# Third buffers for the fp32 one-hots and the sums of two edge stages, a new place for the one-hots, and six dummy products a turn

## The chip, the cores and the metric

The kernel runs on one core of one Trainium2 chip. The metric is the device time of one execution in microseconds, the median of several runs. A core has five engines with queues of their own: TensorE (PE in the profile, its weight loads PEld), VectorE (DVE), ScalarE (ACT), GpSimd (POOL) and SyncE (SP). They meet through semaphores.

## What is computed

A graph network layer on 6250 nodes of 256 features and 100000 edges, sorted by destination: two graph attention convolutions one after the other, beside them a linear attention over all nodes, and then a mixture of 16 experts. The edge part of a convolution, which the change is about:

```
h = (x @ W).reshape(-1, H, C)
e = leaky_relu(alpha_s[src] + alpha_d[dst], 0.2)
ex = exp(e - m[dst])
out = segment_sum(h[src] * ex, dst) / segment_sum(ex, dst)
x  = x + gat2(relu(gat1(xn))) + linear_attention(xn)
x  = x + experts(layernorm(x))
```

Any upper bound may stand for `m` (it cancels); the kernel keeps such a bound for each node.

## The kernel before, in words

The program is a row of stages with a barrier between them. The function `gat_edges` makes two of them, the edge stages: the first (`attention` set) carries the linear attention and the next projection along, the second the mixing and the gate logits. Each goes through 98 chunks of 1024 edges, 8 groups of 128, and through 49 tiles of 128 nodes beside them, a tile's step every second turn. `passes` is read from the data; one pass is enough here.

For a chunk the engines do this. POOL gathers the 1024 source rows of 260 values from the table in HBM, eight indirect DMAs (L929), into one of three buffers `G`, once the sum of the chunk three before is announced (`added`). VectorE makes the transposed bf16 one-hots and the table of the two destination tiles (`one_hot`, L969, L612 and L613). TensorE multiplies them: eight small products into `psD` (`targets`, L1203). VectorE reads `psD` (L977) and makes the logits (L980 to L982), ScalarE takes the exponentials, one copy to `G`, one to `psW` in PSUM (L1110, L1111). VectorE multiplies the gathered rows by them (`edge_scale`, L993). VectorE also makes the fp32 one-hots `hotf` (`placed`, L986). TensorE multiplies `hotf` and `G`, 16 products of 128x128 on 260 columns, into a bank of `psA` (`add`, L1211). VectorE adds the bank to the accumulators of two tiles (`gain`, L1001 twice).

`chunks` lays these steps out as a software pipeline. In turn n an engine runs each of its steps in the written order, a step of offset o for chunk n - o, in a loop of six turns. A step of a tile runs in every second turn. VectorE's order in the first edge stage is logits (1), one-hot (-1), `keys` (6, by tile, even turns), scale (1), `placed` (0), `gain` (3), `denominators` and `sums` (5, by tile, odd turns). TensorE's is targets (1), add (2), and by tile project (8), fin_turn (7), dots (7), values (3, L1219), keys (4, L1225). L1225 waits for what VectorE's `keys` (L1035) of the same turn signals. In the second edge stage VectorE has `scales` in the place of `keys`, before the scale, and `stats` and `with_beta` last; TensorE has `mix`, `gates` and `fin_turn`.

There are two buffers of `hotf` and two banks of `psA`. So `placed` of chunk g waits for the sum of g - 2, and the sum of g for the `gain` of g - 2. The queues of SP bring the indices (after the logits of three chunks before) and the codes (after the one-hot of two before).

Of the kernel before, what the change touches and what calls it, by code (L numbers as in the profile page):

```python
# [23 lines left out]
ds = bass.ds  # L24
# [106 lines left out]
def later(i, n):  # L131

    return not isinstance(i, int) or i >= n
# [627 lines left out]
def gat_edges(nc, layer, srcp, table, codes_d, partition, iota, acc, own, peak, parts, windows, attention, last, sem):  # L761
# [5 lines left out]
    with ExitStack() as ctx:  # L767
# [12 lines left out]
        mark = sb("mark", [P, 1])  # L780
        hotf = sb("hotf", [P, 2, KT, P])
        hotT = sb("hotT", [P, 2, KT, P], BF16)
# [6 lines left out]
        rden = sb("rden", [P, H])  # L789
        psD = pb("psD_e", [P, 2 * KT, 3, H])  # L790
        psW = pb("psW_e", [P, KT * H])
        psA = pb("psA_e", [P, 2, 512])
        if attention:
            xnT_d, eps, wkvT, wq, woutT, zmix, sq, ks, vs, xnT, dotsT, mixM = attention
            a, table_out, ident, dtab, wext, scratch = last
            ss = sb("ss", [P, 3, 2 * MH])
            rkv = sb("rkv", [P, MH])
            psKV = pb("psKV", [P, 2, MI])
            psM = pb("psM", [P, 512])
            psF = pb("psF", [P, 512])  # L800
            hidden, hidT = scratch[:, 0:C], scratch[:, C:2 * C].rearrange("p (k f) -> p k f", k=2)
            bias = scratch[:, 2 * C:2 * C + 2]
        else:
            a, xnT_d, xf_d, moe_d, ident, ones, eps, mixM, pair_hot, extra, w1, weights_in, scratch = last
            psY = pb("psY", [P, 512])
            psX = pb("psX2", [P, 512])
            psG = pb("psG", [P, 512])
            taken = [0]

            def part(n):  # L810
                taken[0] += n
                return scratch[:, taken[0] - n:taken[0]]
            x = [part(C) for b in range(SLOTS)]
            xnT = [part(C) for b in range(SLOTS)]
            hidden, xf, xfT, beta, gate = part(C), part(C), part(C), part(C), part(2 * NX).rearrange("p (k e) -> p k e", k=2)
            bias = part(2 * C)
            gbias = part(NX)
            logits = part(NT * NX).rearrange("p (t e) -> p t e", e=NX)
            st, mv, rs = part(6), part(2), part(3)
            masked = hotf[:].rearrange("p q k f -> p (q k f)")[:, 0:NT * NX].rearrange("p (t e) -> p t e", e=NX)  # L820
            number_i = sb("number_i", [P, NX], I32)
            number = sb("number", [P, NX])
            top = sb("top", [P, NT, 2])
            which = sb("which", [P, NT, 2])
            gap = sb("gap", [P, NT])
            one = sb("one", [P, NT])
# [118 lines left out]
        def _(dve):  # L945
            dve.sem_inc(s["logits"], SLOTS)
            dve.sem_inc(s["target_read"], 1)
            dve.sem_inc(s["acc"], 4)
            dve.sem_inc(s["hotT"], 2)
# [24 lines left out]
            def edge_logits(g, c, q, par, use):  # L974
                logit.at(g * 2)
                dve.wait_ge(s["targets"], g + 1)
                dve.tensor_reduce(both[:], psD[:].rearrange("p k c h -> p k h c"), AX.X, ALU.add).then_inc(s["target_read"], 1)  # L977
                dve.wait_ge(s["target_read"], g + 2)
                dve.wait_ge(s[f"g_in{q}"], 16 * KT * use + 16 * KT)
                logit.link(dve.tensor_tensor(z[:], target, G[:, q, :, C:GW], ALU.add))  # L980
                logit.link(dve.scalar_tensor_tensor(z[:], z[:], SLOPE, z[:], ALU.mult, ALU.max))
                dve.tensor_tensor(t[:], z[:], maximum, ALU.subtract).then_inc(s["logits"], 1)  # L982

            def placed(g, c, q, par, use):
                dve.wait_ge(s["added"], g + SLOTS - 1)
                dve.tensor_tensor(hotf[:, par, :, :], iota[:].rearrange("p (k f) -> p k f", k=1).to_broadcast([P, KT, P]),  # L986
                                  code_r[:, ds(c * KT, KT)].rearrange("p (k f) -> p k f", f=1).to_broadcast([P, KT, P]), ALU.is_equal).then_inc(s["hotf"], 1)
# [7 lines left out]
            def gain(g, c, q, par, use):  # L995
                first = dve.value_load(window_tile[0:1, ds(c, 1)], min_val=0, max_val=NT)
                dve.wait_ge(s["added"], g + 1 + SLOTS)
                for half_of, mask in enumerate((lower, upper)):
                    dve.wait_ge(s["acc"], g * 2 + 4)
                    into = acc[:, ds(first + half_of, 1), :].rearrange("p o f -> p (o f)")  # L1000
                    dve.scalar_tensor_tensor(into, psA[:, par, 0:GW], mask[:, ds(c, 1)], into, ALU.mult, ALU.add).then_inc(s["acc"], 1)  # L1001

            def denominators(t, i, b, use):

                dve.wait_ge(s["hidden"], t + 1)
                if attention:
                    dve.wait_ge(s["out"], t * 2 + 2)
                hold(dve, s["acc"], t * 4 + (8 if isinstance(i, int) and i == NT - 1 else 10), s["tick"])
                d = dest_of(dve, i)
                dve.reciprocal(rden[:], acc[:, ds(d, 1), C:GW].rearrange("p o h -> p (o h)")).then_inc(s["rden"], 1)  # L1010

            def next_pass(r):

                dve.wait_ge(s["acc"], r * (2 * NC) + 2 * NC + 4)
                dve.tensor_scalar(code_r[:], code_r[:], -SPREAD, None, ALU.add).then_inc(s["pass"], 1)
# [7 lines left out]
            if attention:  # L1023
# [15 lines left out]
                dve.sem_inc(s["ks"], 1)  # L1039
                rounds = chunks(dve, both_new(dve), next_pass, (1, edge_logits), (-1, one_hot), (6, keys, True), (1, edge_scale), (0, placed), (3, gain), (5, denominators, True), (5, sums, True))  # L1040

# [9 lines left out]
            else:  # L1051
# [22 lines left out]
                dve.memset(acc[:, NT + 2, :], 4.0).then_inc(s["yb"], 1)  # L1074
                rounds = chunks(dve, both_new(dve), next_pass, (1, edge_logits), (-1, one_hot), (8, scales, True), (1, edge_scale), (0, placed), (3, gain), (5, denominators, True), (7, stats, True), (7, with_beta, True))

# [117 lines left out]
        def _(pe):  # L1194
# [3 lines left out]
            def targets(g, c, q, par, use):  # L1198
                pe.wait_ge(s["dwin"], g + 1)
                pe.wait_ge(s["hotT"], g + 3)  # L1200
                pe.wait_ge(s["target_read"], g + 1)
                for k in range(KT):
                    ins = pe.matmul(psD[:, 2 * k:2 * k + 2, :, :].rearrange("p g c h -> p (g c h)"), hotT[:, par, k, :], dwin[:, q, :], start=True, stop=True)  # L1203
                ins.then_inc(s["targets"], 1)

            def add(g, c, q, par, use):
# [3 lines left out]
                for k in range(KT):  # L1210
                    ins = pe.matmul(psA[:, par, 0:GW], hotf[:, par, k, :], G[:, q, k, :], start=(k == 0), stop=(k == KT - 1))  # L1211
                ins.then_inc(s["added"], 1)

            if attention:
# [37 lines left out]
                pe.sem_inc(s["projected"], 1)  # L1252
                chunks(pe, nothing, nothing, (1, targets), (2, add), (8, project, True), (7, fin_turn, True), (7, dots, True), (3, values, True), (4, keys, True))

# [9 lines left out]
            else:  # L1264
# [26 lines left out]
                pe.wait_ge(s["bias"], 1)  # L1291
                chunks(pe, nothing, nothing, (1, targets), (2, add), (7, mix, True), (12, gates, True), (10, fin_turn, True))

# [465 lines left out]
```

## Time and profile before

| | us |
|---|---|
| median of 3 runs | 3329.04 |
| lowest, highest | 3324.0, 3333.7 |
| profiled execution | 3333.91 |
| its span | 3332.3 |

| engine | busy us | share |
|---|---|---|
| PE | 2101.5 | 63% |
| POOL | 1903.4 | 57% |
| DVE | 1849.8 | 56% |
| ACT | 936.1 | 28% |

The two edge stages take most of the time: the gathers of the first run from 209 us on, and the sums of the second end at 2706 us. Busy times of TensorE are modelled at their ends. The idle time of an engine tells only something where that engine is what others wait for, so the profile is read here by asking of each engine what ended its waits.

### The profile page before, as it was taken

The page shows a single profiled execution, that of the slowest core. Times are in us where ns is not written, and L with a number is a line of the kernel's source. Part 1 is how long each engine was busy: PE and PEld are TensorE (multiplying, and loading weights), DVE is VectorE, ACT ScalarE, POOL GpSimd, SP SyncE. Part 2 cuts the span into 40 slices and gives each one's busy share as a digit, 9 for nine tenths or more (in the row PEclk, how much of TensorE's full clock was granted, in tenths as well). Part 3 has the DMA queues.
Part 4 walks back from the last instruction along what each step waited for, and adds up shares of the span by engine and source line. Part 5 has one row for each costly group of instructions (what it writes and reads, how often), then busy time and mean ns, then how long its engine had stood idle before and what let it go on. Part 6 is the DMA issues. An engine that isn't in the chain of part 4 may idle for free. (4 is left out here: it accounts for less than half of the span.)

```text
span 3332.3 us, 51016 instructions
## 1 busy us (share of the span) xinstructions
PE 2101.5 (63%) x10263; PEld 1622.0 (49%) x10264; DVE 1849.8 (56%) x4382; ACT 936.1 (28%) x2254; POOL 1903.4 (57%) x1918
## 2 busy tenths in 40 slices
PE   0635666666766666644555455566655656999996
PEld 0423444444444444423444344444444545999984
DVE  4655565565655556654555555555555546555555
ACT  0511222222322223220222222222222223444445
POOL 0246666666666666626666666666666621666663
PEclk9967888888888888877777677777777768999998
DMA  2634444444444444434544444444544415555555
GB/s 55 193 104 111 117 120 116 120 117 115 125 118 117 119 119 121 110 127 117 137 129 124 131 127 126 125 129 127 136 127 125 136 51 152 102 100 105 102 96 166
DMA packets 273929, 399.38 MB, mean 120 GB/s; under 512 B 90592, under 2 KB 187255, under 8 KB 273849
## 3 DMA queue, kind: packets, MB, share of 16 engines
q0 software_dynamic: 101728, 251.76, 30.5%
q1 hardware_dynamic: 131417, 104.31, 11.7%
q10 hardware_dynamic: 40720, 42.61, 3.8%
q8 instruction: 21, 0.34, 0.0%
q14 instruction: 43, 0.35, 0.0%
HBM read 344.28 MB, written 54.62 MB: 120 GB/s over the span
## 5 line engine op out<-in xcount | busy, mean ns | idle before, releaser
L929 POOL DMA_INDIRECT gathered<-table,idx x1568 | 1552.4, 990 | 885.9 <-issue 458.7
L1211 PE MATMUL psA_e<-gathered,hotf 128*128 128x260 f32 x3136 | 948.9, 468 | 527.6 <-DVE acc L1001 326.2
L1211 PEld LDWEIGHTS psA_e<-gathered,hotf 128*128 128x128 f32 x3136 | 726.6, 238 | 689.2 <-DVE acc L1001 339.4
L993 DVE TENSOR_TENSOR gathered<-gathered,psW_e 128x2048 f32<-128x2048 f32 x196 | 446.7, 2279 | 0.9 <-ACT psW_e L1111 0.8
L977 DVE TENSOR_REDUCE both_e<-psD_e 128x64 f32<-128x192 f32 x196 | 68.6, 350 | 565.1 <-DMA xnT_d<-xnT 554.9
L1110 ACT ACTIVATE gathered<-t_e 128x32 f32<-128x32 f32 x196 | 45.0, 230 | 1017.2 <-DVE t_e L982 757.4
L986 DVE TENSOR_TENSOR hotf<-iota,code_r 128x1024 f32<-128x1024 bf16 x196 | 239.5, 1222 | 148.2 <-remote 99.7
L1622 POOL DMA_INDIRECT moe_d<-xscaled,xtarget x113 | 179.2, 1586 | 127.3 <-DVE xtarget L1566 51.1
L1594 PEld LDWEIGHTS xpsH<-xxT,w1e 128*128 128x128 f32 x1808 | 221.3, 193 | 6.2 <-ACT xxT L1523 0.4
L1603 PE MATMUL xpsO<-w,hidT 128*128 x904 | 218.8, 385 | 8.2 <-DVE hidT L1555 6.9
L1594 PE MATMUL xpsH<-xxT,w1e 128*128 128x128 f32 x1808 | 222.1, 276 | 0.0
L1219 PE MATMUL psKV<-w 128*128 128x512 f32 x196 | 134.4, 824 | 138.5 <-ACT w L1130 96.3
L1203 PEld LDWEIGHTS psD_e<-dwin,hotT 128*128 128x128 bf16 x1568 | 70.2, 100 | 263.9 <-issue 229.6
L1203 PE MATMUL psD_e<-dwin,hotT 128*128 128x24 bf16 x1568 | 72.4, 176 | 175.4 <-DVE both_e L977 91.3
L1603 PEld LDWEIGHTS xpsO<-w,hidT 128*128 128x128 f32 x904 | 163.9, 191 | 33.4 <-issue 15.1
L1555 DVE TENSOR_SCALAR hidT<-xpsH,b1T 128x128 f32<-128x128 f32 x452 | 127.2, 344 | 94.8 <-issue 44.7
L1225 PE MATMUL psKV<-w 128*128 128x512 f32 x196 | 105.6, 665 | 87.9 <-DVE w L1035 73.4
L1219 PEld LDWEIGHTS psKV<-w 128*128 128x128 f32 x196 | 44.7, 252 | 189.8 <-ACT w L1130 104.9
L1613 POOL DMA_INDIRECT xx<-xf_d,xsource x113 | 111.4, 986 | 40.9 <-issue 33.6
L1529 ACT ACTIVATE w1e<-w 128x1024 f32 x113 | 119.5, 1057 | 49.0 <-issue 33.2
L1110 ACT ACT_TABLE_LOAD x95 | 121.9, 1283 | 11.5 <-issue 8.3
L1165 ACT ACTIVATE w<-w,eps 128x1 f32<-128x1 f32 x49 | 14.5, 295 | 365.4 <-issue 217.0
(309 smaller groups left out, 2856.9 us busy)
## 6 DMA issues: line engine op xcount, KB each, us to landing
codes<-codes_d SPq DMA_DIRECT2D x196, 256.0 KB
gathered<-table,idx POOLq DMA_INDIRECT x1568
w<-in_L_ffn_w ACTq DMA_DIRECT2D x8, 2048.0 KB
xb<-in_L_ffn_b SPq DMA_DIRECT2D x113, 128.0 KB
w<-xnT_d SPq DMA_DIRECT2D x98, 128.0 KB
table<-acc POOLq DMA_DIRECT2D x49, 130.0 KB, 2.7
table<-acc ACTq DMA_DIRECT2D x49, 130.0 KB
xnT_d<-xnT ACTq DMA_DIRECT2D x49, 128.0 KB, 1.9
```

What stands on the lines that cost most here:

```text
L929: pool.indirect_dma_start(out=G[:, q, k, :], out_offset=None, in_=table, in_offset=bass.IndirectOffsetOnAxis(ap=idx[:, q, k:k + 1], axis=0 ...
L986: dve.tensor_tensor(hotf[:, par, :, :], iota[:].rearrange("p (k f) -> p k f", k=1).to_broadcast([P, KT, P]), code_r[:, ds(c * KT, KT)].rea ...
L993: dve.tensor_tensor(f, f, w, ALU.mult).then_inc(s["scaled"], 1)
L1110: act.activation(G[:, q, :, C:GW], t[:], ACT.Exp).then_inc(s["weights"], 1)
L1203: ins = pe.matmul(psD[:, 2 * k:2 * k + 2, :, :].rearrange("p g c h -> p (g c h)"), hotT[:, par, k, :], dwin[:, q, :], start=True, stop=True)
L1211: ins = pe.matmul(psA[:, par, 0:GW], hotf[:, par, k, :], G[:, q, k, :], start=(k == 0), stop=(k == KT - 1))
L1219: ins = pe.matmul(psKV[:, 1, :], xnT[b][:, kc * P:(kc + 1) * P], wkvT[:, kc, 1, :], start=(kc == 0), stop=(kc == 1))
L1529: act.activation(w1e[:, q % 2, :, :].rearrange("p k f -> p (k f)"), w1[:, ds(e, 1), :, :].rearrange("p o k f -> p (o k f)"), ACT.Copy).the ...
L1555: dve.tensor_scalar(hidT[:, q % 2, k * P:(k + 1) * P], psH[:, q % 2, k * P:(k + 1) * P], b1T[:, ds(e, 1), k:k + 1].rearrange("p o k -> p ( ...
L1594: ins = pe.matmul(psH[:, q % 2, k * P:(k + 1) * P], w1e[:, q % 2, kc, k * P:(k + 1) * P], xT[:, q % 2, kc, :], start=(kc == 0), stop=(kc = ...
L1603: ins = pe.matmul(psO[:, q % 2, 0:C], hidT[:, q % 2, k * P:(k + 1) * P], w2[:, ds(e, 1), k, :].rearrange("p o f -> p (o f)"), start=(k == ...
L1622: pool.indirect_dma_start(out=moe_d, out_offset=bass.IndirectOffsetOnAxis(ap=target[:, q % 2:q % 2 + 1], axis=0), in_=scaled[:, q % 2, :], ...
```

## The change

Both edge stages are changed, by the same function.

- `hotf` gets three buffers and `psA` three banks, and they are used by chunk modulo three. So that PSUM's eight banks are enough, `psD` and `psW` share one bank in the first edge stage, and there `targets` also waits until the previous chunk has been scaled.
- `placed` waits for the sum three chunks back, and `add` for the `gain` three back, where it was two.
- VectorE's order is now logits, `placed` of the same chunk (it was one chunk ahead), scale, one-hot, `gain`; in the first edge stage `keys` comes after that, in the second `scales` stays before the scale.
- TensorE has a new step `busy` at the head of each turn: six bf16 products of 128x128 on 512 columns of data that is there already, into the bank of `psA` that the next sum will overwrite. It waits for the `gain` that has freed this bank.

```diff
-        hotf = sb("hotf", [P, 2, KT, P])
+        hotf = sb("hotf", [P, SLOTS, KT, P])
-        psA = pb("psA_e", [P, 2, 512])
+        psA = pb("psA_e", [P, SLOTS, 512])
         if attention:
+            psDW = pb("psDW_e", [P, 512])
+            psD, psW = psDW[:, 0:6 * KT * H].rearrange("p (k c h) -> p k c h", c=3, h=H), psDW[:, 256:256 + KT * H]
...
-            dve.sem_inc(s["acc"], 4)
+            dve.sem_inc(s["acc"], 2 * SLOTS)
...
             def placed(g, c, q, par, use):
-                dve.wait_ge(s["added"], g + SLOTS - 1)
-                dve.tensor_tensor(hotf[:, par, :, :], iota[:].rearrange("p (k f) -> p k f", k=1).to_broadcast([P, KT, P]),
+                dve.wait_ge(s["added"], g + 1)
+                dve.tensor_tensor(hotf[:, q, :, :], iota[:].rearrange("p (k f) -> p k f", k=1).to_broadcast([P, KT, P]),
...
-                    dve.wait_ge(s["acc"], g * 2 + 4)
+                    dve.wait_ge(s["acc"], g * 2 + 2 * SLOTS)
...
-                rounds = chunks(dve, both_new(dve), next_pass, (1, edge_logits), (-1, one_hot), (6, keys, True), (1, edge_scale), (0, placed), (3, gain), (5, denominators, True), (5, sums, True))
+                rounds = chunks(dve, both_new(dve), next_pass, (1, edge_logits), (1, placed), (1, edge_scale), (-1, one_hot), (3, gain), (6, keys, True), (5, denominators, True), (5, sums, True))
...
-                rounds = chunks(dve, both_new(dve), next_pass, (1, edge_logits), (-1, one_hot), (8, scales, True), (1, edge_scale), (0, placed), (3, gain), (5, denominators, True), (7, stats, True), (7, with_beta, True))
+                rounds = chunks(dve, both_new(dve), next_pass, (1, edge_logits), (1, placed), (8, scales, True), (1, edge_scale), (-1, one_hot), (3, gain), (5, denominators, True), (7, stats, True), (7, with_beta, True))
...
                 pe.wait_ge(s["target_read"], g + 1)
+                if attention and later(c, 1):
+                    pe.wait_ge(s["scaled"], g)
...
-                    ins = pe.matmul(psA[:, par, 0:GW], hotf[:, par, k, :], G[:, q, k, :], start=(k == 0), stop=(k == KT - 1))
+                    ins = pe.matmul(psA[:, q, 0:GW], hotf[:, q, k, :], G[:, q, k, :], start=(k == 0), stop=(k == KT - 1))
                 ins.then_inc(s["added"], 1)
+
+            def busy(g, c, q, par, use):
+
+                pe.wait_ge(s["acc"], g * 2 + 2)
+                for k in range(6):
+                    pe.matmul(psA[:, q, :], parts[:].rearrange("p t c h -> p (t c h)")[:, 512:512 + P], parts[:].rearrange("p t c h -> p (t c h)")[:, 0:512], start=True, stop=True)
...
-                chunks(pe, nothing, nothing, (1, targets), (2, add), (8, project, True), (7, fin_turn, True), (7, dots, True), (3, values, True), (4, keys, True))
+                chunks(pe, nothing, nothing, (2, busy), (1, targets), (2, add), (8, project, True), (7, fin_turn, True), (7, dots, True), (3, values, True), (4, keys, True))
...
-                chunks(pe, nothing, nothing, (1, targets), (2, add), (7, mix, True), (12, gates, True), (10, fin_turn, True))
+                chunks(pe, nothing, nothing, (2, busy), (1, targets), (2, add), (7, mix, True), (12, gates, True), (10, fin_turn, True))
```

## Rows read from the trace of the kernel before

**Rows 1.** The page's parts 1 and 2: engines' busy time, and clock in 40 slices.
```profile
PE 2101.5 (63%) x10263; PEld 1622.0 (49%) x10264; DVE 1849.8 (56%) x4382; ACT 936.1 (28%) x2254; POOL 1903.4 (57%) x1918
...
PEclk9967888888888888877777677777777768999998
```

**Rows 2.** Groups by line (busy us, mean ns, idle before and releasers), 300:1400 then 1560:2660.
```profile
L929 POOL DMA_INDIRECT gathered<-table,idx x714 | 699.1, 979 | 406.4 <-issue 202.0 <-remote 160.6 <-PE psA_e L1211 43.8
...
L929 POOL DMA_INDIRECT gathered<-table,idx x711 | 702.4, 988 | 398.0 <-issue 208.7 <-remote 121.6 <-PE psA_e L1211 67.6
L1211 PE MATMUL psA_e<-gathered,hotf 128*128 128x260 f32 x1425 | 466.6, 498 | 336.8 <-DVE acc L1001 197.2 <-issue 125.5 <-DVE hotf L986 14.1
```

**Rows 3.** The same groups over the whole span.
```profile
L929 POOL DMA_INDIRECT gathered<-table,idx x1568 | 1552.4, 990 | 885.9 <-issue 458.7 <-remote 296.6 <-PE psA_e L1211 118.6
...
L986 DVE TENSOR_TENSOR hotf<-iota,code_r 128x1024 f32<-128x1024 bf16 x196 | 239.5, 1222 | 148.2 <-remote 99.7 <-PE psA_e L1211 27.2 <-issue 21.1
...
L977 DVE TENSOR_REDUCE both_e<-psD_e 128x64 f32<-128x192 f32 x196 | 68.6, 350 | 565.1 <-DMA xnT_d<-xnT 554.9 <-issue 9.5 <-PE psD_e L1203 0.8
```

**Rows 4.** Timeline of the first edge stage: start us, us, engine and line, idle before.
```profile
816.34 0.35 PE L1203 MATMUL psD_e<-dwin,hotT 128*128 128x24 bf16 x8
...
830.31 0.36 DVE L977 TENSOR_REDUCE both_e<-psD_e 128x64 f32<-128x192 f32 x1 [11.73 <-DMA xnT_d<-xnT]
...
836.69 0.35 PE L1203 MATMUL psD_e<-dwin,hotT 128*128 128x24 bf16 x8
...
837.33 3.77 PE L1211 MATMUL psA_e<-gathered,hotf 128*128 128x260 f32 x16 [0.29 <-issue]
...
839.57 0.35 DVE L977 TENSOR_REDUCE both_e<-psD_e 128x64 f32<-128x192 f32 x1
```

**Rows 5.** Timeline of POOL, 780:860: gathers with over 0.31 us idle before them.
```profile
807.02 1.38 POOL L929 DMA_INDIRECT gathered<-table,idx  x1 [2.53 <-remote]
...
831.26 0.94 POOL L929 DMA_INDIRECT gathered<-table,idx  x1 [3.93 <-remote]
843.83 0.94 POOL L929 DMA_INDIRECT gathered<-table,idx  x1 [2.77 <-remote]
856.22 1.38 POOL L929 DMA_INDIRECT gathered<-table,idx  x1 [2.68 <-PE psA_e L1211]
```

**Rows 6.** Timeline of the second edge stage.
```profile
2022.18 0.36 DVE L977 TENSOR_REDUCE both_e<-psD_e 128x64 f32<-128x192 f32 x1 [11.84 <-DMA xnT_d<-xnT]
```

**Rows 7.** Groups over the whole span: the keys product, its loads, the bf16 loads.
```profile
L1225 PE MATMUL psKV<-w 128*128 128x512 f32 x196 | 105.6, 665 | 87.9 <-DVE w L1035 73.4
...
L1225 PEld LDWEIGHTS psKV<-w 128*128 128x128 f32 x196 | 35.7, 201 | 133.6 <-DVE w L1035 90.5 <-issue 43.0
...
L1203 PEld LDWEIGHTS psD_e<-dwin,hotT 128*128 128x128 bf16 x1568 | 70.2, 100 | 263.9 <-issue 229.6
```

**Rows 8.** Timeline: an odd turn's values product and sums, then an even turn.
```profile
833.45 3.40 PE L1219 MATMUL psKV<-w 128*128 128x512 f32 x4 [8.24 <-ACT w L1130]
...
838.47 1.19 DVE L1026 TENSOR_REDUCE ss<-w 128x16 f32<-128x1024 f32 x1
...
843.71 0.69 DVE L1035 TENSOR_TENSOR w<-psKV,rkv 128x512 f32<-128x512 f32 x1
...
844.32 2.28 DVE L993 TENSOR_TENSOR gathered<-gathered,psW_e 128x2048 f32<-128x2048 f32 x1
844.45 1.98 PE L1225 MATMUL psKV<-w 128*128 128x512 f32 x4 [2.46 <-DVE w L1035]
...
846.27 0.35 PE L1203 MATMUL psD_e<-dwin,hotT 128*128 128x24 bf16 x8
...
848.58 5.46 PE L1211 MATMUL psA_e<-gathered,hotf 128*128 128x260 f32 x16 [1.95 <-DVE acc L1001]
```

**Rows 9.** Windows of 1560:2660 and 3000:3100: busy of each engine, granted clock, DMA.
```profile
1560.00:2660.00 1100.00, 632.70 (x2831) 492.80 (x2830) 601.21 (x1237) 242.57 (x611) 702.33 (x711) 0.75 0.47 129
...
3000.00:3100.00 100.00, 98.82 (x681) 92.18 (x680) 54.02 (x242) 49.37 (x81) 67.83 (x54) 1.00 0.59 104
```

More of the change, by code:

```diff
@@ L789, in gat_edges @@
         rden = sb("rden", [P, H])
-        psD = pb("psD_e", [P, 2 * KT, 3, H])
-        psW = pb("psW_e", [P, KT * H])
-        psA = pb("psA_e", [P, 2, 512])
+        psA = pb("psA_e", [P, SLOTS, 512])
         if attention:
@@ L804, in gat_edges @@
             a, xnT_d, xf_d, moe_d, ident, ones, eps, mixM, pair_hot, extra, w1, weights_in, scratch = last
+            psD = pb("psD_e", [P, 2 * KT, 3, H])
+            psW = pb("psW_e", [P, KT * H])
             psY = pb("psY", [P, 512])
@@ L976, in edge_logits @@
                 dve.wait_ge(s["targets"], g + 1)
-                dve.tensor_reduce(both[:], psD[:].rearrange("p k c h -> p k h c"), AX.X, ALU.add).then_inc(s["target_read"], 1)
+                dve.tensor_reduce(both[:], (psD if attention else psD[:]).rearrange("p k c h -> p k h c"), AX.X, ALU.add).then_inc(s["target_read"], 1)
                 dve.wait_ge(s["target_read"], g + 2)
@@ L998, in gain @@
                 for half_of, mask in enumerate((lower, upper)):
-                    dve.wait_ge(s["acc"], g * 2 + 4)
+                    dve.wait_ge(s["acc"], g * 2 + 2 * SLOTS)
                     into = acc[:, ds(first + half_of, 1), :].rearrange("p o f -> p (o f)")
-                    dve.scalar_tensor_tensor(into, psA[:, par, 0:GW], mask[:, ds(c, 1)], into, ALU.mult, ALU.add).then_inc(s["acc"], 1)
+                    dve.scalar_tensor_tensor(into, psA[:, q, 0:GW], mask[:, ds(c, 1)], into, ALU.mult, ALU.add).then_inc(s["acc"], 1)
             def denominators(t, i, b, use):
@@ L1007, in denominators @@
                     dve.wait_ge(s["out"], t * 2 + 2)
-                hold(dve, s["acc"], t * 4 + (8 if isinstance(i, int) and i == NT - 1 else 10), s["tick"])
+                hold(dve, s["acc"], t * 4 + (4 if isinstance(i, int) and i == NT - 1 else 6) + 2 * SLOTS, s["tick"])
                 d = dest_of(dve, i)
@@ L1012, in next_pass @@
             def next_pass(r):
-                dve.wait_ge(s["acc"], r * (2 * NC) + 2 * NC + 4)
+                dve.wait_ge(s["acc"], r * (2 * NC) + 2 * NC + 2 * SLOTS)
                 dve.tensor_scalar(code_r[:], code_r[:], -SPREAD, None, ALU.add).then_inc(s["pass"], 1)
```

## The prediction

> **What bounds the kernel now.** I began with the page: no engine is full, POOL is busy for 57% of the span and PE for 63%, and TensorE's granted clock is near 0.8 through the middle [rows 1]. That middle is the two edge stages, about 1215 us each, 98 chunks each. The grouped lines of 1100 us out of each stage say who works there: 714 gathers of L929 in the first and 711 in the second, that is 89 chunks in 1100 us, or 12.33 and 12.38 us a chunk [rows 2]. A gather takes 0.98 us; POOL's issue time between gathers is 202.0 / 714 = 0.28 us, so the eight of a chunk need about 10.1 us, plus 0.3 between chunks. POOL cannot do a chunk in less than about 10.4. The other 1.95 us are pauses: 160.6 + 43.8 us in the first window, 121.6 + 67.6 in the second. Over the whole kernel they are 296.6 + 118.6 = 415 us [rows 3]. This is all that the change can win here.
>
> What does POOL wait for? A gather into one of the three buffers waits until the sum of the chunk three before (L1211) is announced. The timeline shows something odd about that announcement. The products of chunk 48's targets begin at 816.34 and take 0.35 us, and VectorE, whose next instruction needs nothing else, reads them only at 830.31 after 11.73 us idle [rows 4]. The sum that begins at 837.33 and takes 3.77 us ends at 841.10, and POOL, done shortly after, restarts at 843.83 after a pause of 2.77. But a target product at 836.69 is read without a wait at 839.57. Read against POOL's restarts [rows 5], the pattern is this: what TensorE finishes in the first 6 us or so after POOL restarts is seen at once; what it finishes later is seen only once POOL has stopped, 2 to 3 us after its last gather. I call this the late signal. It repeats through both stages (554.9 us of idle time before L977 in all [rows 3]; in the second stage the read at 2022.18 is one [rows 6]). Its cause isn't shown by this trace. The wait is labelled with a DMA of an earlier stage, which can't be meant.
> The Trainium skill (Perfetto Trace Analysis, Tensor Engine Instruction) says that a product's end in a profile is computed, and that its semaphore follows only when PSUM has acknowledged the write. No row here shows that acknowledgement.
>
> So POOL runs through one or two chunks and then must stop so that signals get through. The restarts at 807.02, 831.26, 843.83 and 856.22 give 24.24, 12.57 and 12.39 us: two chunks, one, one, 49.2 us for four [rows 5]. A pair costs 12.12 a chunk, a single 12.4 to 12.6.
>
> **Part one: third buffers, placed moved.** Before, `placed` of turn n waits for the sum of chunk n-2, and stands in front of `gain`; the next sum waits for that `gain`. Thus one late sum blocks the following one; L986 stands idle for 99.7 us before it, the labels call it remote [rows 3]. After it, `placed` waits for the sum three back, and the sum for a `gain` one older. Two sums can be finished while the signals are held, and both are seen at the next stop: the next run of POOL is a pair. VectorE does the same work in another order. After the logits came one-hot and, in even turns, `keys`, then L993, L986 and `gain`; now L986, 1.22 us, alone stands between the logits and L993, and hides the exponentials. In the second stage nothing follows that could hold TensorE, so I expect pairs: 12.12 instead of 12.38 - 0.25 x 97 chunks = **-24 us**.
>
> **Part two: what the new order delays in the first stage.** `keys` (L1035) now stands behind one-hot and `gain`. TensorE's keys product (L1225) waits for it, 73.4 us of products and 90.5 of their weight loads already [rows 7]. TensorE is in order, and behind L1225 are queued the dummies, the next targets and the next sum. Before, in rows 8: L1035 at 843.71, then L993 at 844.32, L1225 at 844.45 beside it, targets at 846.27 and the sum at 848.58, right after `gain`. L1225 and the targets were covered by L993. The logits of that turn begin at 839.57 [rows 4], so all of VectorE's work up to the sum's start is 848.58 - 839.57 = 9.0 us. In the new order the same instructions end with `keys`: it is ready at 9.0. Then L1225 2.0 (up to 3.4, as L1219 at the low clock), dummies 1.5, targets 0.4: the next targets are ready at 12.9 after the logits began, where they came at 846.27 - 839.57 = 6.7. The odd turn takes VectorE 839.57 - 830.31 = 9.3 us [rows 4], `sums` (1.19) in it. So two chunks need 9.3 + 12.9 = 22.2 us on a loop that runs through both engines, up to 25 at the low clock. That alone is under the 24.8 of two singles; but the targets now end 9 us after a restart, past the 6, and are held to the next stop. Following four chunks through by this rule I get cycles near 12.4, 13.8, 12.4 and 13.6, a mean of 13.05, an estimate. (13.05 - 12.33) x 97 = **+70 us**. The ends: 0 if the targets still slip in early, +120 (13.6 a chunk) if every product runs at the low clock.
>
> The added wait of `targets` for `scaled` (first stage; both results share a bank) has L993 of the previous chunk in front of it. What is queued behind is that chunk's own sum, which needs L993 anyway; it starts 0.4 to 0.6 us later. This is in the 13.05.
>
> **Part three: the dummies.** 6 x 196 products, 128x128 on 512 columns of bf16, at the head of each turn. The trace has none. From below: the L1203 products, bf16 on 24 columns, 8 in 0.35 us, so 0.26 us for six. From above: fp32 on 512 columns, L1219's four in 3.40 us at the low clock, 5.1 us for six. Nearest is fp32 on the same 512 columns, halved for the type, as a bf16 weight load is 0.100 us against 0.201 [rows 7]: half of L1225's 1.98 for four is 1.5 for six, of L1219's 3.40 it is 2.6 [rows 8]. I take 1.5 in the loop above and keep 0.26 and 5.1 for the range. Their wait is for a `gain` three chunks back, long past. In the second stage they fall in TensorE's idle time (336.8 us before L1211 in 1100 [rows 2]); in the first they stand behind L1225, in the loop above.
> The Trainium skill (TensorE: Matmul & The Clock Gate, "Wait — 56ns, not 53.3ns?") gives columns over 2.4 GHz plus 2.5 ns, and columns over 1.2 GHz when cold. By that six cost 1.3 or 2.6 us, an estimate, and the sum stays.
> What they may give back is clock: 16 products of a sum take 3.77 us at full clock and 5.46 when part of them is at 1.2 GHz [rows 4, 8]; the granted share in the second stage is 0.75 [rows 9]. But a sum then ends at 9 instead of 10.5 after a restart, in both cases past the 6 us. So I book nothing.
>
> **The sum.** The profiled execution is 3333.9 us with a span of 3332.3; 3333.9 + 70 - 24 = 3380. The median is 4.9 below the profiled execution, so 3375.
>
> **Rivals.**
> A. Pairs in both stages: the first stage's loop of 22.2 us is under a pair's 24.2, and if the targets escape the hold, POOL runs in pairs: -0.21 x 97 and -0.25 x 97, -45, 3284. For it: old pairs exist in both stages. Against it: the 9 us.
> B. Nothing changes in the pattern; the held signals set the stops as before: 3329, within 10.
> C. The pauses go. If the hold came of TensorE standing idle, dummies would end it, and POOL would run at 10.4: -1.95 x 195 = -380, 2949; with runs of three, a third of that, 3200. Against it: sums were held while TensorE was working without a break (837.33 to 841.10).
> D. Slower by more: the low clock keeps the first stage's loop at 13.6 (+120), and in the second the dummies, 2.6 us behind each late `mix`, cost the pairs and 0.4 a chunk (+39): 3488. It decides where TensorE's path per two chunks exceeds POOL's 24.8.
> E. A warm clock in both stages. The mechanism is that dummies fill the idle time so that all fp32 products run at 2.4 GHz: L1225 or L1219 1.9 instead of 3.4, sums 3.77 instead of 5.46; the first stage's loop is 3 us shorter per pair of turns, which takes back its +70, and 3333.9 - 24 - 4.9 = 3305 is left. The Trainium skill (TensorE: Matmul & The Clock Gate, "What's actually happening") says that idleness drops the clock and work restores it; by that rule, the trace agrees that the clock is 0.75 in the second stage, with idle time, and 1.00 in the dense experts' stage [rows 9].
>
> **How the numbers follow.** Forecast 0.40 (3375, its own range 3345 to 3410). A 0.20, B 0.12, C 0.08, D 0.12, E 0.08. A measurement here can tell about 0.3%, 10 us. Faster: A, C, E = 0.36 and a little of B, 0.37. Same: most of B and the lower edge of the forecast, 0.13. Slower: 0.50. For 8 in 10 the range leaves out C and most of D: 3255 to 3450.
>
> **What would show it.** Gathers' pauses (remote and L1211) in the second window near 165 us instead of 189, with restarts 24 us apart; in the first above 240, with L977 or L1211 behind L1225. L986 without idle time. L1225's wait for L1035 well above 73.4. The granted clock hardly higher in the first. I am wrong if the late signals no longer come in bursts after POOL's stops, if restarts are 24 us apart in the first stage, or if a sum in an odd turn starts within 3 us of L993's end.

## The result, and the profile after

| | before | after |
|---|---|---|
| median, us | 3332.23 (10 runs) | 3375.47 (10 runs) |
| lowest to highest | 3324.0 to 3351.87 | 3368.32 to 3381.41 |
| span of the profiled execution | 3332.3 | 3374.7 |
| first edge stage, first gather to last sum's end | 1223.9 | 1281.0 |
| second edge stage, the same | 1223.1 | 1211.3 |

The changed kernel takes 1.0127 of the time before, 95% interval 1.0108 to 1.0146: 43 us more. The stages' times are from the first and last row of their gathers and sums in the timelines. The first stage lost 57.1 us, the second won 11.8.

The page of the changed kernel, parts 1 and 2 (as [rows 1]):

```profile
PE 2340.6 (69%) x11341; PEld 1686.2 (50%) x11440; DVE 1824.3 (54%) x4382; ACT 935.7 (28%) x2254; POOL 1919.8 (57%) x1918
...
PEclk9967888888888888886877778787877777999998
```

TensorE is busy for 239 us more, and its granted clock has hardly moved in the first stage (0.84 over 300 to 1400 us, where it was 0.85). The groups by line, 300 to 1400 us (as the first of [rows 2]; the sum is now L1215, the dummies L1222, keys' product L1235, `placed` L988):

```profile
L931 POOL DMA_INDIRECT gathered<-table,idx x681 | 670.5, 985 | 430.5 <-issue 194.0 <-PE psA_e L1215 119.4 <-remote 117.1
...
L1235 PE MATMUL psKV<-w 128*128 128x512 f32 x172 | 160.6, 1089 | 279.2 <-DVE w L1037 211.7 <-issue 67.5
L1222 PE MATMUL psA_e<-parts 128*128 128x512 bf16 x468 | 137.4, 435 | 3.2 <-issue 0.8 <-DVE acc L1003 0.2
...
L988 DVE TENSOR_TENSOR hotf<-iota,code_r 128x1024 f32<-128x1024 bf16 x85 | 104.2, 1226 | 0.0
```

POOL's pauses in the first window grew from 204.4 to 119.4 + 117.1 = 236.5 us, for 681 gathers instead of 714 (above 240 was forecast, so this just missed). TensorE stands before keys' product for 211.7 us on VectorE's L1037, over the whole kernel for 228.7 where it was 73.4 [rows 7]. The dummies' wait costs nothing (0.2 us on L1003), and `placed` has no idle time left. In the second stage, 1600 to 2700 us, the pauses fell from 189.2 [rows 2] to 143.1 + 23.8 = 166.9 us:

```profile
L931 POOL DMA_INDIRECT gathered<-table,idx x718 | 722.2, 1006 | 378.8 <-issue 211.7 <-remote 143.1 <-PE psA_e L1215 23.8
```

Now an even turn of the first stage, the one with `keys`, and the start of the odd one behind it, from the timeline of the changed kernel (columns as in [rows 4]):

```profile
759.98 0.36 DVE L979 TENSOR_REDUCE both_e<-psDW_e 128x64 f32<-128x192 f32 x1 [3.15 <-DMA xnT_d<-xnT]
...
762.22 2.28 DVE L995 TENSOR_TENSOR gathered<-gathered,psDW_e 128x2048 f32<-128x2048 f32 x1
...
766.66 0.48 DVE L1003 SCALAR_TENSOR_TENSOR acc<-psA_e,upper,acc 128x260 f32 x1
...
767.62 0.69 DVE L1037 TENSOR_TENSOR w<-psKV,rkv 128x512 f32<-128x512 f32 x1
768.37 3.78 PE L1235 MATMUL psKV<-w 128*128 128x512 f32 x4 [7.41 <-DVE w L1037]
...
771.94 1.80 PE L1222 MATMUL psA_e<-parts 128*128 128x512 bf16 x6
773.58 0.35 PE L1207 MATMUL psDW_e<-dwin,hotT 128*128 128x24 bf16 x8
773.79 3.75 PE L1215 MATMUL psA_e<-gathered,hotf 128*128 128x260 f32 x16
773.97 0.36 DVE L979 TENSOR_REDUCE both_e<-psDW_e 128x64 f32<-128x192 f32 x1 [5.66 <-PE psDW_e L1207]
...
778.37 0.94 POOL L931 DMA_INDIRECT gathered<-table,idx  x1 [7.66 <-PE psA_e L1215]
```

The chunk is scaled at 764.50, and its sum starts at 773.79, 9.3 us later, though the scaled rows were the last thing it needed. TensorE's queue is why: keys' product waits for `keys` behind one-hot and `gain`, runs at the low clock (granted 0.50; 3.78 us where 1.98 is a quick one [rows 8]; TensorE had stood still for 7.41), then come dummies, targets and sum. It takes 3.4 to 3.8 us in 46 of the 49 turns with `keys`, where it did so in 5 before. The next targets end 773.93 - 759.98 = 13.95 us after the logits began. Over chunks 4 to 93 this stretch has a mean of 14.13 us, and that of the odd turns 7.58: 21.7 us of work for two chunks, worked out from the starts and ends of these rows. Before they were 6.52 and 7.25. The rest of the cycle are the times until VectorE reads the targets, 2.45 us after the odd and 1.52 after the even turn's stretch: 25.7 us from the logits of one chunk to those of the second after it. POOL's restarts show how that is paid, in single chunks with a long pause now and then (8 of 83 pauses of that stage are over 5 us long, counting those at a chunk's start); the restarts around these rows, beside the one at 778.37 above:

```profile
748.50 0.94 POOL L931 DMA_INDIRECT gathered<-table,idx  x1 [3.90 <-remote]
...
760.92 0.95 POOL L931 DMA_INDIRECT gathered<-table,idx  x1 [2.71 <-PE psA_e L1215]
...
790.87 0.95 POOL L931 DMA_INDIRECT gathered<-table,idx  x1 [2.29 <-remote]
...
803.30 0.94 POOL L931 DMA_INDIRECT gathered<-table,idx  x1 [2.73 <-PE psA_e L1215]
...
815.81 0.94 POOL L931 DMA_INDIRECT gathered<-table,idx  x1 [2.49 <-remote]
```

### The profile page after: what moved, and what is told of

The parts are those of the page before. It is cut to its first block and busy times, and to the rows that moved or that the text cites. A ratio compares the mean times of both kernels' runs of the same rounds, so it can differ in the third digit from the quotient of the medians.

```text
span 3374.7 us, 53242 instructions
## 1 busy us (share of the span) xinstructions
PE 2340.6 (69%) x11341; PEld 1686.2 (50%) x11440; DVE 1824.3 (54%) x4382; ACT 935.7 (28%) x2254; POOL 1919.8 (57%) x1918
## 5 line engine op out<-in xcount | busy, mean ns | idle before, releaser
L1215 PE MATMUL psA_e<-gathered,hotf 128*128 128x260 f32 x3136 | 859.5, 431 | 205.9 <-issue 205.5
L1215 PEld LDWEIGHTS psA_e<-gathered,hotf 128*128 128x128 f32 x3136 | 656.5, 215 | 336.9 <-issue 226.9
L1235 PE MATMUL psKV<-w 128*128 128x512 f32 x196 | 177.4, 1058 | 296.3 <-DVE w L1037 228.7
L1222 PE MATMUL psA_e<-parts 128*128 128x512 bf16 x1078 | 319.3, 430 | 54.5 <-issue 48.5
L1222 PEld LDWEIGHTS psA_e<-parts 128*128 128x128 bf16 x1176 | 128.3, 110 | 276.0 <-issue 199.6
L979 DVE TENSOR_REDUCE both_e<-psDW_e 128x64 f32<-128x192 f32 x98 | 34.7, 354 | 391.1 <-PE psDW_e L1207 191.2
L988 DVE TENSOR_TENSOR hotf<-iota,code_r 128x1024 f32<-128x1024 bf16 x196 | 240.2, 1226 | 0.0
L1235 PEld LDWEIGHTS psKV<-w 128*128 128x128 f32 x196 | 56.1, 315 | 365.3 <-DVE w L1037 244.2
L995 DVE TENSOR_TENSOR gathered<-gathered,psW_e 128x2048 f32<-128x2048 f32 x98 | 223.4, 2279 | 0.0
L995 DVE TENSOR_TENSOR gathered<-gathered,psDW_e 128x2048 f32<-128x2048 f32 x98 | 223.3, 2279 | 0.0
L1003 DVE SCALAR_TENSOR_TENSOR acc<-psA_e,lower,acc 128x260 f32 x196 | 95.7, 488 | 172.9 <-issue 136.8
L979 DVE TENSOR_REDUCE both_e<-psD_e 128x64 f32<-128x192 f32 x98 | 34.4, 351 | 217.3 <-DMA xnT_d<-xnT 205.3
L1229 PE MATMUL psKV<-w 128*128 128x512 f32 x196 | 108.2, 681 | 48.5 <-issue 27.2
```

Source lines behind the costliest of these rows:

```text
L988: dve.tensor_tensor(hotf[:, q, :, :], iota[:].rearrange("p (k f) -> p k f", k=1).to_broadcast([P, KT, P]), code_r[:, ds(c * KT, KT)].rearr ...
L995: dve.tensor_tensor(f, f, w, ALU.mult).then_inc(s["scaled"], 1)
L1215: ins = pe.matmul(psA[:, q, 0:GW], hotf[:, q, k, :], G[:, q, k, :], start=(k == 0), stop=(k == KT - 1))
L1222: pe.matmul(psA[:, q, :], parts[:].rearrange("p t c h -> p (t c h)")[:, 512:512 + P], parts[:].rearrange("p t c h -> p (t c h)")[:, 0:512] ...
L1229: ins = pe.matmul(psKV[:, 1, :], xnT[b][:, kc * P:(kc + 1) * P], wkvT[:, kc, 1, :], start=(kc == 0), stop=(kc == 1))
L1235: ins = pe.matmul(psKV[:, 0, :], xnT[b][:, kc * P:(kc + 1) * P], wkvT[:, kc, 0, :], start=(kc == 0), stop=(kc == 1))
```

## The experiments

The runs were made on several chips, on which the kernel before took 3330 (e1 to e4), 3301 (e5 to e8), 3304 (e9 to e11) and 3302 us (e12). So versions are compared by their ratio to the kernel before on the same chip.

### e1: the changed kernel without dummies

```diff
-                chunks(pe, nothing, nothing, (2, busy), (1, targets), (2, add), ...
+                chunks(pe, nothing, nothing, (1, targets), (2, add), ...
```

> The changed kernel (3375) without the six dummy products, in both stages. My theory: in the first stage the loop that costs the time goes through TensorE's queue (keys product of 3.8 us behind VectorE's late `keys`, dummies 1.6, targets 0.4, sum 3.8); without the dummies every odd chunk's sum starts 1.6 us earlier, but TensorE's clock falls, so its sums take 4.4 instead of 3.8 us: the first stage stays within 0.2 us a chunk of the changed kernel's 12.87, in the second pairs stay. About 3370, 3355 to 3385. Rival, the dummies are the cost (8.3 us of delay in a 49-fold loop): under 3340. Rival, the dummies' clock is worth more than their time: over 3385.

Measured 3306.28 us, ratio 0.993 (0.9904 to 0.9957). My theory fell, the first rival held. The dummies are not a small term on the late `keys`: without them the change is faster than the kernel before. The first stage takes 1215.2 us (1281.0 with them), the second 1199.5 (1211.3). The clock did fall, from 0.84 to 0.83 in that stage, and a sum takes 4.43 us in the mean instead of 3.83, but that costs less than the dummies, some 1.6 us a turn. Keys' product stays late and slow:

```profile
L1235 PE MATMUL psKV<-w 128*128 128x512 f32 x196 | 169.9, 1018 | 251.6 <-DVE w L1037 134.2 <-issue 117.2
```

### e2: the changed kernel with the early keys

```diff
-  (1, edge_logits), (1, placed), (1, edge_scale), (-1, one_hot), (3, gain), (6, keys, True), ...
+  (1, edge_logits), (1, placed), (6, keys, True), (1, edge_scale), (-1, one_hot), (3, gain), ...
```

> The changed kernel with one step moved: in VectorE's order of the first stage `keys` stands ahead of `edge_scale` again, one-hot and `gain` stay behind. My theory, late `keys` hold up TensorE's keys product and with it the next targets and the next sum: the odd chunks' sums start about 5 us earlier, the first stage falls from 12.87 to 12.3 us a chunk or less, -57 us, 3318, range 3300 to 3335. Rival, it is the shared bank of `psD` and `psW` (targets wait for `scaled`) or the dummies: the first stage stays at 12.8 and more, 3370.

Measured 3322.97, ratio 0.9978 (0.9964 to 0.9992): 52 us less than the changed kernel, as expected. The work of two turns, logits to next targets, is 16.2 us instead of 21.7. So late `keys` cost 1.5% where the dummies stand beside them.

### e3: the kernel before with the dummies

```diff
+            def busy(g, c, q, par, use):
+                pe.wait_ge(s["acc"], g * 2 + 2)
+                ... six products into psA[:, par, :]
-                chunks(pe, nothing, nothing, (1, targets), ...
+                chunks(pe, nothing, nothing, (2, busy), (1, targets), ...
```

> The kernel before with the six dummy products a turn and nothing else. My theory: sums end 1.5 us later in a turn but are seen only at POOL's stops anyway, 3332 within 10, with a higher granted clock. Rival, dummies on the path: 1.6 us for each late chunk, over 3350. Rival, the clock pays: sums of 3.8 instead of 4.4 and 5.3 us, under 3315.

Measured 3391.22, ratio 1.0174 (1.0146 to 1.0203). I was wrong, and the rows show another mechanism than in the changed kernel: with two banks the dummies' wait is real. TensorE stands 700 us before them, where it stood 326 us before the sums for the same `gain` in the kernel before. The groups over the whole span:

```profile
L1218 PE MATMUL psA_e<-parts 128*128 128x512 bf16 x1078 | 401.8, 527 | 718.2 <-DVE acc L1001 700.2 <-issue 18.0
L986 DVE TENSOR_TENSOR hotf<-iota,code_r 128x1024 f32<-128x1024 bf16 x196 | 240.0, 1225 | 371.4 <-remote 368.3 <-PE psA_e L1211 3.1
```

One turn of it in the second stage:

```profile
2004.21 1.23 DVE L986 TENSOR_TENSOR hotf<-iota,code_r 128x1024 f32<-128x1024 bf16 x1 [2.50 <-remote]
2004.88 1.39 POOL L929 DMA_INDIRECT gathered<-table,idx  x1 [2.48 <-remote]
...
2005.76 0.48 DVE L1001 SCALAR_TENSOR_TENSOR acc<-psA_e,upper,acc 128x260 f32 x1
2006.29 2.74 PE L1218 MATMUL psA_e<-parts 128*128 128x512 bf16 x6 [5.24 <-DVE acc L1001]
...
2008.83 0.41 PE L1203 MATMUL psD_e<-dwin,hotT 128*128 128x24 bf16 x8
```

`placed` waits for a late sum, `gain` stands behind it, the dummies wait for that `gain`, and the targets, which need none of this, stand behind the dummies. Both stages slow down alike, 1255.7 and 1249.8 us. The granted clock of 0.86 over the span, the second highest of all versions, doesn't make up for it. No run has the wait without the products on two banks, so what each of them costs here is not shown.

### e4: buffers and banks alone

```diff
-  (1, edge_logits), (1, placed), (1, edge_scale), (-1, one_hot), (3, gain), (6, keys, True), ...
+  (1, edge_logits), (-1, one_hot), (6, keys, True), (1, edge_scale), (0, placed), (3, gain), ...
```

(against the changed kernel; the second stage's order likewise, and no dummies)

> Three buffers and banks (with the shared bank and its wait in the first stage), but both orders of VectorE as in the kernel before, and no dummies. My theory, a late sum no longer blocks the next one and the old place of `keys` costs nothing: both stages a little faster, 12.25 a chunk, 3310, range 3295 to 3325. Rival, the shared bank costs the first stage 0.4 us a chunk by itself: its share of the loss shows as 12.7 and more there, 3355 and over. Rival, buffers bring nothing: 3332 within 5.

Measured 3297.35, ratio 0.9891 (0.9861 to 0.992). As expected: first stage 1213.8 us, second 1199.3, a gain of 24 us in the second. The bank that `psD` and `psW` share costs nothing that shows. This version and e7 below differ only in the place of the one-hots in VectorE's order, and their ratios are 0.9891 and 0.9892: the gain comes from the third buffers and banks, and the new place of `placed` adds nothing that shows.

### e5: the wait alone

```diff
-                for k in range(6):
-                    pe.matmul(psA[:, q, :], ...)
```

> The changed kernel whose step `busy` keeps its wait for `gain` and issues no product. The version without the step took 3306, the changed kernel 3375. If the 1.6 us of the products in TensorE's queue ahead of the targets are the cost, this one takes 3306 within 8. If it is the wait (the head of the turn waits for a `gain` three chunks back and holds the targets), it stays near 3375.

Measured 3282.54, ratio 0.9927 (0.9902 to 0.9951), the same as e1. The wait is free with three banks; the products themselves are the cost.

### e6: twice the products

```diff
-                for k in range(6):
+                for k in range(12):
```

> The changed kernel with twelve dummy products a turn in the place of six. If they are paid on a loop through both engines, 10.0 + 15.7 us for two chunks of the first stage, and twice 1.5 us lie in it, the first stage grows by up to 1.5 us a chunk, 98 x 1.5 = 147, and the second, which has some 2 us of slack, by 0 to 75: 3520, range 3460 to 3600. Rival: the cost of the six is that of restarting the stream (loads, the wait), not of their length: under 3420.

Measured 3478.46, ratio 1.0542 (1.0498 to 1.0587); against the changed kernel's 1.0127 that is 4.1%, 138 us, or 3513 us on the chip of the 3520 that I expected. The rival, that only restarting the stream costs, falls. Against e5, on the same chip, the first stage takes 1366.0 us in place of 1206.3, with work of 24.0 us a pair of turns and 13.73 us a chunk; the second 1215.8 in place of 1183.4, so it hides most of them, and not all.

### e11: three products

```diff
-                for k in range(6):
+                for k in range(3):
```

> The changed kernel with three dummy products a turn. None gives a ratio of 0.993, six 1.013, twelve 1.054. If their cost starts where the two-chunk loop of the first stage passes POOL's 24.8 us (it stands at 24.5 without them, 25.7 with six), half of them cost less than half: 0.996 to 1.001. If each product costs its time from the first on, 1.003. If the warmer clock pays for the first few: under 0.993.

Measured 3306.51, ratio 1.0018 (0.9993 to 1.0043). None, three, six and twelve give 0.993, 1.0018, 1.0127, 1.0542: 0.9, 1.1 and 4.2%. The interval takes in both of the first two theories, so this run doesn't tell whether the cost starts at a threshold; only the last step is clearly steeper (0.7% a product against 0.3 to 0.4). The profiled execution, the fastest of the nine, has a first stage of 1217.8 us, with 57 stops of POOL at a chunk's start, 3 of them over 5 us; the changed kernel has 83 and 8.

### e7: early keys and no dummies

```diff
-                chunks(pe, nothing, nothing, (2, busy), (1, targets), (2, add), ...
+                chunks(pe, nothing, nothing, (1, targets), (2, add), ...
-  (1, placed), (1, edge_scale), (-1, one_hot), (3, gain), (6, keys, True), ...
+  (1, placed), (6, keys, True), (1, edge_scale), (-1, one_hot), (3, gain), ...
```

> The changed kernel without the dummies and with `keys` ahead of `edge_scale` again in the first stage. With the dummies, the move of `keys` was worth 52 us (3375 to 3323). If the late keys product only costs because the dummies had used up the slack of the loop, little of that is left here: 3300, 3290 to 3308 (3306 without the move). If the two costs add, 3254.

Measured 3263.31, ratio 0.9892 (0.9848 to 0.9935). The move of `keys` is worth 1.5% with the dummies and 0.4% without, which is within the two intervals. The two costs don't simply add: together they cost more than one by one, as two edits do that are drawn from the same slack.

### e9: the dummies behind the sum

```diff
-                chunks(pe, nothing, nothing, (2, busy), (1, targets), (2, add), ...
+                chunks(pe, nothing, nothing, (1, targets), (2, add), (1, busy), ...
```

> The changed kernel with its six dummy products behind the sum (for the bank of the next sum) in the place of the head of the turn, in both stages. If only their place ahead of the targets costs, because TensorE has idle time behind the sum in which they would be free, this one comes near the version without them: a ratio to the kernel before of 0.993 to 1.000. If their time is paid wherever they stand in TensorE's order, since the next turn's targets queue behind them too, it stays near the changed kernel's 1.013.

Measured 3315.8, ratio 1.0033 (0.9998 to 1.0069): half of their cost is gone, half stays. The even turn's stretch is 12.45 us again, as in e5 (12.45), but the odd turn's rose to 8.93 (7.65 in e5). Their place matters, but in both places tried they stand in the way of something behind them in the queue.

### e8: half the bytes of the gathers

The kernel before, gathering half of each row; the other half, which is left out, is filled once with 0.01 at the start, and the output is not that of the network.

```diff
-  pool.indirect_dma_start(out=G[:, q, k, :], out_offset=None, in_=table,
+  pool.indirect_dma_start(out=G[:, q, k, 130:260], out_offset=None, in_=table.rearrange("n (a b) -> (n a) b", a=2),
```

> The kernel before, gathering 130 of a row's 260 values (520 bytes in the place of 1040, as many rows and gathers); the other half of a row isn't read, so the output isn't the reference's. In the trace, signals of TensorE that came late were released when the gathers' DMA queue had run empty. If the bytes in that queue hold them, they come sooner here, POOL pauses less, and the kernel takes 2950 to 3200. If POOL's own work of issuing holds them, or the number of rows, nothing changes: 3330 within 20, with pauses of 2 to 3 us as before.

Measured 3311.6, ratio 1.0025 (1.0004 to 1.0046), as the second theory has it. The read traffic fell from 344 to 240 MB, and the late signals stayed. The groups over the whole span, to be read beside [rows 3]:

```profile
L929 POOL DMA_INDIRECT gathered<-table,idx x1568 | 1561.2, 996 | 847.8 <-issue 455.3 <-remote 259.0 <-PE psA_e L1212 120.2
...
L978 DVE TENSOR_REDUCE both_e<-psD_e 128x64 f32<-128x192 f32 x196 | 69.0, 352 | 581.3 <-DMA xnT_d<-xnT 569.5 <-issue 9.1 <-PE psD_e L1204 2.7
```

So it isn't the number of bytes in flight that holds the signals. That POOL's issuing or the number of rows holds them, the rest of that theory, is not told apart by this run.

### e10 and e12: a rest between the gathers

Both are e7 with a fill of a scratch tile on POOL between the fourth and the fifth gather, which nothing reads.

```diff
+                    if k == 4:
+                        hold(pool, s["rest"], g + 1, s["tick"])
+                        pool.memset(rest[:], 0.0).then_inc(s["rest"], 1)
```

> The version without dummies and with the early `keys` (ratio 0.989), in which POOL fills a scratch tile between the fourth and the fifth gather of each chunk, an estimate of 1.8 us from its 0.20 us for 128x128: a rest about as long as the gathers' queue needs to run dry (1.7 us after a last gather). If TensorE's late signals come through whenever the gathers rest, they come twice as often, the pauses at the chunks' ends nearly go, and a chunk takes 10.4 + 1.8 = 12.2 us: a ratio of 0.99 to 1.00. If such a rest lets nothing through, the pauses stay and 1.8 x 196 = 353 us are added: up to 1.09.

Measured 3410.35, ratio 1.0333 (1.0316 to 1.0351). The first theory is right on the signals and too low on the time. In the groups over the whole span the waits of POOL for L1220 and the remote ones are gone, and so is the idle time before the reading of `psD`, 565.1 us in [rows 3] and 356.9 in e7:

```profile
L936 POOL DMA_INDIRECT gathered<-table,idx x1568 | 1647.4, 1051 | 465.9 <-issue 418.1 <-POOL rest L935 31.4 <-DMA idx<-srcp 11.5
...
L935 POOL MEMSET rest<- 128x2300 f32 x196 | 398.8, 2034 | 0.1
...
L984 DVE TENSOR_REDUCE both_e<-psD_e 128x64 f32<-128x192 f32 x98 | 34.1, 348 | 2.7 <-issue 2.7
L984 DVE TENSOR_REDUCE both_e<-psDW_e 128x64 f32<-128x192 f32 x98 | 34.0, 347 | 0.0
```

POOL makes no pause of over 0.5 us in either stage, and from the last gather's end to the sum's end a chunk needs 12.4 us in the mean instead of 17.5 in e7. The kernel is bound by POOL alone at 12.73 us a chunk: eight gathers at 1.25, the rest of 2.03, and 0.7 more in one gather of each chunk, the third (1.64 to 1.78 us in the timeline where the others take 0.95). Why that one is slower is open.

```diff
-        rest = sb("rest", [P, 2300])
+        rest = sb("rest", [P, 400 if attention else 1100])
```

> The version with the rest of 2.04 us, in which POOL never paused for over 0.5 us and a chunk took 12.73 us, with shorter rests: 400 values in the first stage, 1100 in the second, by 2.04 us for 2300 an estimate of 0.43 and 1.03 us. Without pauses a chunk then takes 12.73 less 1.61 and less 1.01, 11.1 and 11.7 us. If any rest between gathers lets TensorE's late signals through in time: 98 x (11.1 - 12.05) and 98 x (11.7 - 11.94) against the version without rests, a ratio near 0.955. If the rest has to be as long as the gathers' queue needs to run dry (1.7 us), both rests are lost time or the pauses come back beside them: a ratio of 0.99 to 1.03. If only the second is long enough: pauses in the first stage alone, 0.985 to 1.00.

Measured 3260.43, ratio 0.9863 (0.9835 to 0.9892), the fastest version, though not told apart from e7 and e4 (0.9892 and 0.9891). The groups over the whole span:

```profile
L936 POOL DMA_INDIRECT gathered<-table,idx x1568 | 1582.9, 1009 | 633.7 <-issue 437.0 <-remote 161.1 <-PE psA_e L1220 15.7
L935 POOL MEMSET rest<- 128x400 f32 (+1 forms) x196 | 145.7, 743 | 0.1
```

By stage, from the gathers' gaps of over 0.5 us: the rest of 0.46 us leaves 55 pauses with 133.7 us (59 with 164.7 in e7), and 12.07 us a chunk, no gain; the rest of 1.03 us leaves 18 with 40.5 (52 with 149.1), and 11.87 us a chunk (11.94). So a short rest lets few signals through, one of 1 us most, one of 2 us all that matter; but what a rest takes from POOL is about what it saves. My 0.955 was wrong, and the outcome, in time and in the place of the pauses, is that of my third theory. The two rests were tried in different stages, so their length isn't told apart from the stage.

## Why the prediction was right, and where it was not

The number was 3375, and 3375.47 came. That it fits so closely is luck: the stages were to change by +70 and -24 us and changed by +57.1 and -11.8, two errors of 13 and 12 us that cancel. By its steps:

**The late signal** holds as a pattern. In the changed kernel 50 of 54 signals of sums and targets that end in the first 3 us after a restart are seen within 1 us, and most later ones come late (the prediction had 6 us); e8 rules out the number of the gathers' bytes, and in e10 and e12 the signals come through when POOL does something else than gather for 1 to 2 us. Whether the rest of the transfers or POOL's own fill lets them through was not told apart. What holds them is open.

**Pairs in the second stage, -24 us.** The window's pauses were to be near 165 us and are 166.9. But the stage won 11.8 us, not 24. e1 and e4 show the whole 24 (1223.1 to 1199.5 and 1199.3), so the size of part one was right, and the dummies took half of it back. The step that failed there is the sentence that in the second stage they fall in TensorE's idle time. The mechanism of part one failed too, and its size was luck: the pairs were there before, and no more of them came. From POOL's stops at a chunk's start (gaps over 0.5 us), this stage ran 33 single chunks and 30 pairs before, 27, 29 and 3 runs of three in the changed kernel, 33, 23 and 5 in e1, and 25, 29 and 3 in e4. What fell in e1 is the length of a stop, from 3.19 to 2.72 us in the mean, and with it a single chunk, from 12.70 to 12.30 us. Why the third buffers shorten it was not tested.

**The first stage, +70 us.** It came to +57. The path was right: L1225 behind the late `keys`, then dummies, targets and sum. I had 12.9 us from the logits to the next targets in the even turn and 9.3, with a wait in it, from logits to logits in the odd one; measured were 14.13 and 7.58 + 2.45 = 10.0, so 24.2 where I had 22.2 ("up to 25 at the low clock"). The term that was mis-sized is keys' product, 3.6 us in the mean in place of the 2.0 I took. The step that failed is what follows from the targets ending late: I had them held to POOL's next stop. They wait only 1.52 us in the mean, and the loss comes as a sum that misses a stop and makes POOL wait longer (7.66 us in the rows above), not as cycles of 12.4 and 13.8. Of the 36 single chunks of odd number 26 take 12.0 to 12.5 us and eight take 16.5 to 18.3. These eight make up some 40 of the 57 us, an estimate from 5 us more in each; the rest fits with the pairs, of which there were 27 before and 9 now.

**Whose cost it is** I had wrong. I booked the 70 us on the moved `keys` and nothing on the dummies. The four versions with three banks are 0.9892 (early `keys`, none), 0.993 (late, none), 0.9978 (early, dummies) and 1.0127 (both): each alone costs 0.4 and 0.9%, both together 2.4%. The work for a pair of turns is 14.6, 20.6, 16.2 and 21.7 us. With the waits for the announcements it makes 23.9, 24.5, 24.8 and 25.7 us, which is the cycle of two chunks by definition and so no bound that explains it. What it shows is the slack: with early `keys` about 9 us of waits are left, with late ones 4, and from there to the changed kernel the work grows by 1.1 us and the cycle by 1.2. The sum of work is not the measure by itself: e11 has 21.5 us of it and a cycle of 24.4. The long stops of POOL in the first stage go along with the even turn's stretch: 12.3 us and one stop over 5 us in e1, 12.45 and none in e5, 12.45 and one in e9, 13.4 and three in e11, 14.1 and eight in the changed kernel, 15.45 and 28 in e6. The dummies' 1.5 us were in my loop, but I didn't ask what the loop would be without them, nor that slack is paid out once.

**Part three, the dummies' size.** 1.5 us was expected, and 1.46 to 1.80 is common in the timeline; over the first stage their rows give 1.24 to 2.75 us a turn, 1.6 in the mean (in half of the turns one of the six has no row). The Trainium skill (TensorE: Matmul & The Clock Gate, "Wait — 56ns, not 53.3ns?") gives 1.3 or 2.6, an estimate from its times for one product; most turns of the trace lie near the warm figure, the slowest, 2.75 us, near the cold one. The wait for `gain` was free, as said.

**Rivals.** The clock (E) is real as a mechanism: sums of the first stage fell from 4.41 to 3.83 us. It was not enough, as keys' product rose from 665 to 1058 ns each, waiting longer before it. C, the dummies end the hold, did not come: the pauses stayed. Nor did A, pairs in both stages: in the first there are 9. B, nothing changes, falls by the first stage's 57 us. Of D two mechanisms are seen, keys' product at the low clock and the dummies' cost in the second stage, but smaller than it had them.

## What to carry to other kernels

In an engine that runs in order, filler work is only free if nothing behind it in the queue is on a loop; add up the loop with and without it, and with the other edits, since two edits that each fit into the slack may not fit together. A filler that waits for a buffer gives that wait to all that stands behind it (e3); with a third buffer the wait was harmless (e5). Where POOL issues many indirect gathers in a row, look whether TensorE's results are seen in time; more buffers between the engines helped here (1.1%, e4). And count what a mechanism is said to change, here the pairs, in the kernel before too: a number that fits doesn't show it.

## What the hardware showed that I had not expected

- Signals of TensorE's products that end in a run of gathers are seen up to 24 us late (e7), and come through when POOL's gathers rest. With a fill of 2.03 us in the middle of each chunk the longest delay is 5.4 us and the mean 1.6, where it was 4.9 without (from the times of the semaphores' updates against the ends of the products; 245 and 342 of the 392 have one of their own). Half the bytes leave the pattern as it is.
- A clock that is higher by 0.04 (0.86 in e3 against 0.82 before) goes with a kernel that is 1.7% slower: what the higher clock saves is less than what the dummies that raise it cost.
- The same kernel took 3330 on one chip and 3301 to 3304 on others; only ratios on one chip tell versions apart here.
